# Storing the last channel of a spectrum in two halves of images, and a new order at the start

### What is the reference?

```python
# x: (64 images, 3 channels, 224, 224) float32
f = jnp.fft.fftshift(jnp.fft.fft2(images))          # fftshift over all four axes
f = (f * mask)[:, :, cy - 96:cy + 96, cx - 96:cx + 96]
power = jnp.abs(f)
ps = power.reshape(B, C, 192 * 192)[:, :, idx].reshape(B, C, 16, BIN)   # idx: sorted by radius
tokens = ps.transpose(0, 2, 1, 3).reshape(B, 16, C * BIN) @ W.T + b     # 16 rings -> 16 tokens of 192
h = concat([cls, tokens], 1) + positions                                # 64 x 17 x 192
h = layernorm(h + causal_attention(h))
h = layernorm(h + ffn(h))     # attention without mask, then 8 experts (top 2 of a gate), hidden 768, gelu
```

### What was edited?

The record of each channel is laid out anew: two halves of 32 images, each with both signs side by side (256 B a half), in the SBUF buffer and in the table. The last channel is stored as two halves, the first as soon as 40 of the 48 groups have their roots, the second behind the last root. The ring stage reads the new layout: VectorE joins the signs of a step in four instructions of 192 columns each, where it had two of 384.
At the start the first image group is loaded ahead of the DFT matrix and of two index tables, and VectorE does both folds of that group. Ahead of the inversion stand six fillers, where there were three.

```diff
-    R = power[0:FREQ].rearrange("p u (k s b) -> p u k s b", s=2, b=BATCH)
+    R = power[0:FREQ].rearrange("p u (k a s b) -> p u a k s b", a=2, s=2, b=HALF_BATCH)
...
     def program_sync(sp):
-        sp.dma_start(dft[:, :], dft_in).then_inc(dft_in_s, 16)
...
+        def half_of(half):
+            part = slice(half * 2 * HALF_BATCH, (half + 1) * 2 * HALF_BATCH)
+            p = PASSES - 1
+            for rows, cols in ((all_but_one, slice(0, FREQ)), (last_row, slice(0, FREQ - 1)), (last_row, slice(FREQ - 1, FREQ))):
+                sp.dma_start(records[rows, cols, p, part],
+                             power[rows, p % R_BUFS].rearrange("p (k e) -> p k e", k=FREQ)[:, cols, part]).then_inc(stored[p], 16)
...
         for g in range(Y_RING):
             load(g, g)
+            if g == 0:
+                sp.dma_start(dft[:, :], dft_in).then_inc(dft_in_s, 16)
         load_constants(sp)
...
         for c in range(CHANNELS):
             sp.dma_start(wt[:, c], w_tok[:, c]).then_inc(wt_in, 16)
+        sp.wait_ge(root_done, GROUPS - HALF_GROUPS)
+        half_of(0)
         sp.wait_ge(root_done, GROUPS)
-        part_of(PASSES - 1, 0, FREQ, all_but_one)
-        part_of(PASSES - 1, 0, FREQ, last_row)
+        half_of(1)
...
         def step(t, j):                                   # GpSimd, spectrum
-            if not isinstance(t, int) or t < GROUPS:
+            if isinstance(t, int) and t == 0:
+                pool.wait_ge(fold_done, 1)
+            elif not isinstance(t, int) or t < GROUPS:
                 fold_group(t, j)
...
         fold_odd(0, 0)                                    # VectorE, spectrum
+        dve.tensor_tensor(fold[:, 0, 0], img[:, 0, 0], img[:, 0, 1], ALU.add).then_inc(fold_done, 1)
...
             for half in range(2):                         # VectorE, rings
-                kept = rows[:, j % RING, half, :].rearrange("p (d b) -> p d b", b=BATCH)
-                other = scaled[:, j % SCALED, half, :].rearrange("p (d b) -> p d b", b=BATCH)
-                last = dve.scalar_tensor_tensor(out=points[:, j % SWAPPED].rearrange("p c s h b -> p (c s) h b")[:, :, half, :],
-                                                in0=kept, scalar=swaps[:, 1, bass.ds(2 * n + half, 1)], in1=other,
-                                                op0=ALU.mult, op1=ALU.add)
+                kept, other = [buf.rearrange("p (c a s b) -> p c a s b", c=CHANNELS, a=2, s=2)
+                               for buf in (rows[:, j % RING, half, :], scaled[:, j % SCALED, half, :])]
+                for a in range(2):
+                    last = dve.scalar_tensor_tensor(out=points[:, j % SWAPPED, :, :, half, a * HALF_BATCH:(a + 1) * HALF_BATCH],
+                                                    in0=kept[:, :, a], scalar=swaps[:, 1, bass.ds(2 * n + half, 1)],
+                                                    in1=other[:, :, a], op0=ALU.mult, op1=ALU.add)
...
-        busy_work(pe, W, psum[:, 6, :], 3)
+        busy_work(pe, W, psum[:, 6, :], 6)
         pe.wait_ge(numbers_set, 1)
...
         def load_constants(sp):
+            sp.dma_start(rank_row[:, :], a["rank_row"]).then_inc(index_in, 16)
+            sp.dma_start(swaps[:, :, :], a["swaps"]).then_inc(index_in, 16)
...
-            eng.wait_ge(stored[-1], 32)
+            eng.wait_ge(stored[-1], 96)
...
         def _(sp):
-            sp.dma_start(rank_row[:, :], a["rank_row"]).then_inc(index_in, 16)
-            sp.dma_start(swaps[:, :, :], a["swaps"]).then_inc(index_in, 16)
             spec[0](sp)
```

More of the change, by code:

```diff
@@ L27 @@
 RECORD = CHANNELS * 2 * BATCH
+HALF_BATCH = BATCH // 2
+PARTS = 2 * CHANNELS
 PATCHES = 2
@@ L154 @@
 PASS_GROUPS = GROUPS // PASSES
+HALF_GROUPS = PASS_GROUPS // 2
 PASS_ENDS = [PASS_GROUPS * (p + 1) for p in range(PASSES)]
@@ L339, in root @@
             act.wait_ge(root_room, g + 1)
-            out = R[:, bass.ds(g // PASS_GROUPS % R_BUFS, 1), :, :, bass.ds(g % PASS_GROUPS * G_IMGS, G_IMGS)]
-            act.activation(out.rearrange("p u k s i -> p (u s) i k"), ss[:, j % SS_RING], ACT.Sqrt
+            out = R[:, bass.ds(g // PASS_GROUPS % R_BUFS, 1), bass.ds(g // HALF_GROUPS % 2, 1), :, :,
+                    bass.ds(g % HALF_GROUPS * G_IMGS, G_IMGS)]
+            act.activation(out.rearrange("p u a k s i -> p (u a s) i k"), ss[:, j % SS_RING], ACT.Sqrt
                            ).then_inc(root_done, 1)
@@ L417, in tokens_of_rings @@
     ends_scaled = in_normed[:, 0:2 * RECORD].rearrange("p (t e n) -> p t e n", t=2, e=2)
-    patch = in_normed[:, 2 * RECORD:4 * RECORD].rearrange("p (t c s b) -> p t c s b", t=2, c=CHANNELS, s=2)
+    patch = in_normed[:, 2 * RECORD:4 * RECORD].rearrange("p (t d s b) -> p t d s b", t=2, d=PARTS, s=2)
     tok = x_all[:, 0:BINS // 2, :]
@@ L459, in program_sync @@
             sp.dma_start(table[RECORDS + t * P:RECORDS + (t + 1) * P, :],
-                         patch[:, t % 2].rearrange("p c s b -> p (c s b)")).then_inc(patch_stored[t % 2], 16)
+                         patch[:, t % 2].rearrange("p d s b -> p (d s b)")).then_inc(patch_stored[t % 2], 16)
         ones = a["all_ones"].rearrange("(h p) n -> h (p n)", h=2)[:, 0:xT.shape[2]]
@@ L590, in scale_ends @@
             for e in range(2):
-                act.activation(ends_scaled[:, t % 2, e, :].rearrange("p (c b) -> p c b", c=CHANNELS),
-                               ends(t)[:, e, :].rearrange("p (c s b) -> p c s b", c=CHANNELS, s=2)[:, :, 1, :],
+                act.activation(ends_scaled[:, t % 2, e, :].rearrange("p (d b) -> p d b", d=PARTS),
+                               ends(t)[:, e, :].rearrange("p (d s b) -> p d s b", d=PARTS, s=2)[:, :, 1, :],
                                ACT.Identity, scale=swaps[:, 0, 2 * STEPS + 2 * t + e, None]).then_inc(ends_scaled_done, 1)
@@ L601, in step @@
             for half in range(2):
-                last = act.activation(scaled[:, j % SCALED, half, :].rearrange("p (c s b) -> p c s b", c=CHANNELS, s=2),
-                                      rows[:, j % RING, half, :].rearrange("p (c s b) -> p c s b", c=CHANNELS, s=2
+                last = act.activation(scaled[:, j % SCALED, half, :].rearrange("p (d s b) -> p d s b", d=PARTS, s=2),
+                                      rows[:, j % RING, half, :].rearrange("p (d s b) -> p d s b", d=PARTS, s=2
                                                                            )[:, :, ::-1, :], ACT.Identity,
@@ L648, in join_ends @@
                     out=patch[:, t % 2, :, e, :],
-                    in0=ends(t)[:, e, :].rearrange("p (c s b) -> p c s b", c=CHANNELS, s=2)[:, :, 0, :],
+                    in0=ends(t)[:, e, :].rearrange("p (d s b) -> p d s b", d=PARTS, s=2)[:, :, 0, :],
                     scalar=swaps[:, 1, 2 * STEPS + 2 * t + e, None],
-                    in1=ends_scaled[:, t % 2, e, :].rearrange("p (c b) -> p c b", c=CHANNELS),
+                    in1=ends_scaled[:, t % 2, e, :].rearrange("p (d b) -> p d b", d=PARTS),
                     op0=ALU.mult, op1=ALU.add).then_inc(patch_done, 1)
```

### What did one profiled run look like?

One profiled execution on the slowest core, in us unless ns is written; L12 is line 12 of the kernel. 1 busy time (PEld: TensorE's weight loads), 2 busy tenths in 40 slices (PEclk: granted clock), 3 DMA queues, 4 the chain that ended last, 5 costly groups with the idle time before them and its releaser, 6 DMA issues. The chain is left out here.

```text
span 874.8 us, 16725 instructions
## 1 busy us (share of the span) xinstructions
PE 748.2 (86%) x5833; PEld 640.5 (73%) x5834; DVE 523.5 (60%) x970; ACT 433.3 (50%) x840; POOL 452.7 (52%) x371
## 2 busy tenths in 40 slices
PE   5999999999999801587886888799999998999996
PEld 4888888888888701586885778777757675999995
DVE  3899999999999703244544435459868764222223
ACT  1777777777787821243434424324233321555551
POOL 4578777787777514755675667400053033444420
PEclk9999999999999955789996899799999997999998
DMA  9845448854687466534443444320000474111103
GB/s 237 221 116 143 125 132 225 225 176 123 187 224 221 185 177 178 164 111 127 121 140 109 127 136 127 108 75 3 3 0 2 161 218 135 51 54 51 48 24 119
DMA packets 72986, 111.71 MB, mean 128 GB/s; under 512 B 8391, under 2 KB 52396, under 8 KB 72556
## 3 DMA queue, kind: packets, MB, share of 16 engines
q1 hardware_dynamic: 60014, 75.66, 30.6%
q0 software_dynamic: 11776, 34.62, 13.8%
q10 hardware_dynamic: 1152, 0.84, 0.3%
HBM read 91.04 MB, written 20.06 MB: 127 GB/s over the span
## 5 line engine op out<-in xcount | busy, mean ns | idle before, releaser
L551 PE MATMUL psum<-power,tT 128*128 128x192 f32 x864 | 168.7, 354 | 83.8 <-DVE tT L663 60.5
L551 PEld LDWEIGHTS psum<-power,tT 128*128 128x128 f32 x864 | 156.2, 208 | 93.2 <-issue 71.5
L492 POOL DMA_INDIRECT rows<-power_table,rank_row x144 | 147.2, 1022 | 102.8 <-issue 40.6
L295 PE MATMUL ps<-dft,fold 112*112 112x97 f32 x1536 | 169.7, 265 | 19.2 <-POOL fold L262 10.9
L295 PEld LDWEIGHTS ps<-dft,fold 112*112 112x112 f32 x1536 | 164.0, 179 | 27.8 <-DVE folded L367 15.3
L269 POOL TENSOR_TENSOR ss<-uv 97x388 f32<-97x388 f32 x96 | 119.5, 1266 | 77.9 <-ACT uv L335 77.9
L663 DVE SCALAR_TENSOR_TENSOR tT<-rows,swaps,scaled 128x384 f32<-128x384 f32 x144 | 81.2, 612 | 89.0 <-PE psum L551 37.6
L602 ACT ACTIVATE scaled<-rows,swaps 128x384 f32<-128x384 f32 x144 | 77.9, 605 | 65.0 <-DMA rows<-power_table,rank_row 48.4
L367 DVE TENSOR_TENSOR folded<-ps,far 112x388 f32<-112x388 f32 x192 | 98.6, 554 | 17.6 <-ACT far L323 17.6
L262 POOL TENSOR_TENSOR fold<-img 112x896 f32<-112x896 f32 x48 | 102.0, 2125 | 12.4 <-DMA img<-in_x 7.4
L384 DVE TENSOR_TENSOR uv<-ps,odd 97x388 f32<-97x388 f32 x192 | 98.6, 555 | 14.3 <-ACT odd L328 12.7
(11 more groups left out here) (175 smaller groups left out, 883.5 us busy)
## 6 DMA issues: line engine op xcount, KB each, us to landing
img<-in_x SPq DMA_DIRECT2D x48, 784.0 KB, 5.2
power_table<-power SPq DMA_DIRECT2D x16, 576.0 KB
power<-in_w_tok SPq DMA_DIRECT2D x3, 1728.0 KB, 10.3
power_table<-power SPq DMA_DIRECT2D x1, 4656.0 KB
power<-in_w SPq DMA_DIRECT2D x8, 579.0 KB, 7.8
power<-in_w SPq DMA_DIRECT2D x4, 1152.0 KB, 10.8
rows<-power_table,rank_row POOLq DMA_INDIRECT x144
expert_inputs<-normed SPq DMA_DIRECT2D x3, 288.0 KB, 2.4
```

Source lines behind the costliest of these rows:

```text
L295: last = pe.matmul(ps1[0:HALF, j % 2, i, col:col + FREQ], fold[:, j // UPG % FOLD_RING, part, x0:x0 + HALF], dft[:, part * FREQ:(part + 1) ...
L492: pool.indirect_dma_start(out=rows[:, j % RING, half, :], out_offset=None, in_=table[0:RECORDS if j < PLAIN else ROWS, :], in_offset=bass. ...
L551: last = pe.matmul(ps[:, q % 2, 0:DIM], points[:, j % SWAPPED, c, s].rearrange("p h b -> p (h b)"), wt[:, c, s, chunk, :], start=(chunk == ...
```

### How fast was the old version?

| | us |
|---|---|
| median of 3 runs (lowest, highest) | 881.49 (880.05, 882.3) |
| the profiled execution, and its span | 876.64, 874.8 |
| busy in the span: PE, DVE, ACT, POOL | 748.2, 523.5, 433.3, 452.7 |
| the joining of two signs on VectorE (line 663), 144 of 128x384, one | 0.612 |
| the gathers on GpSimd (line 492), 144, one, without the 0.30 us between them | 1.022 |
| idle before the matmuls of the ring stage (line 551), most of it until line 663 | 83.8 |

### Faster or slower?

Run time went down by 0.73%.

| | before | after |
|---|---|---|
| median of the timed runs, us | 880.27 (23 runs, 874.2 to 883.35) | 874.48 (23 runs, 867.46 to 886.0) |
| ratio to before, 95% interval | | 0.9927 (0.9904 to 0.995) |
| the profiled execution, its span, us | 876.64, 874.8 | 868.4, 866.5 |

The kernel is 0.73% faster, 6.4 us of 880.3 with an interval of 4.4 to 8.5 us. 871.5 us was forecast. The ratio and its interval leave out two slow runs of the kernel after (882.13 and 886.0 us).

What follows compares the result with a forecast made beforehand. The prediction put the 23.8 us wait for the last channel's store wholly on the path and held the spectrum stage bound by TensorE; -7 - 2.5 - 2.5 + 2 = -10 gave 871.5 us, range 862 to 882.

Steps and rivals of the forecast that it cites:

- The shorter wait: Between last root and VectorE going on: the 23.8 us wait shrinks by about 7 us, second half 15, queueing 2.
- a bound by bytes: Last channel's second half, stored behind the last root: if bytes decide, about 11 us (9 plus a landing of 2).
- one by packets: Last channel's second half, stored behind the last root: if packets decide, about 20 us, as it has as many packets.
- queueing behind weights and first half: Before the last root: token weights and first half need some 30 us of DMA, just about fit; 2 us charged.
- the 356 GB/s: DMA rate seen at the token weights, issued at about 281 us; at it the weights take 15 us.
- The forecast's danger: Last channel's store: 256 B packets take twice 31 ns, halves 37 us each, kernel about 905 us; slower given 0.14.
- The start: First image group: earlier load and VectorE fold of 1.1 us let TensorE start some 2.5 us sooner; -2.5 us.
- The step that failed: Spectrum stage: bounded by TensorE, it moves with TensorE's start, some 2.5 us sooner.
- The inversion: Three more fillers fill 2.6 of 3.2 us idle; 36 matmuls (7.12 us at half clock) at full clock save 2.5 us.
- The joins: Ring stage: four joins of 192 columns take 1.5 us a step instead of 1.2; 2 us charged.
- its 0.3 us a step: Ring stage: extra join time per step, most of it hidden because steps come every 3.1 us.

### Why was the prediction right, and which terms were off?

The main cause of the gain is that half of the last channel's bytes leave under the last groups of the spectrum, so that every engine waits less for the store behind the last root: 16.83 us instead of 23.79. With the last channel stored whole behind the last root, and all else as changed (but the last row of 97 packets, stored at once), the wait was 23.64 us and the ratio to the kernel before 1.0036, against 0.9927 for the full change. The smaller records are no gain by themselves: with both halves behind the last root the wait was 32.10 us and the ratio 1.0087.

**The shorter wait, forecast -7 us: measured -6.96 us.** The size was right, its two parts were not, and that they add up is luck. The forecast took 15 us for the second half, midway between a bound by bytes (11 us) and one by packets (20 us), and 2 us for queueing behind weights and first half. Nothing queued: the DMA engines were nearly idle (0.05 of their time) for the last 6.9 us before the last root. The weights had gone faster than forecast: the 356 GB/s came from a window in which the transfer only began, and from 284 us on they moved at 435 GB/s in the same kernel. The half itself took 16.8 us. At full rate a packet of 256 B took 20 ns and one of 512 B 31 ns, so 582 packets for each of 16 engines are 11.6 us (an estimate). But from the last root the sync queue was taken by the 9,312 packets until 325.6 us, 14.6 us, about as long as for the whole channel with as many packets and twice the bytes (15.4 us). Only then did the small stores of the last row go out, which landed at 327.6. The 16 landings of the 9,312 packets came between 321.1 and 326.2 us, those of the whole channel, its last row among them, between 326.4 and 334.2 us. The whole channel ends 8 us after its issue, the half 2 us after it.

Whether issuing sets its own pace of 1.5 ns a packet, or is held up by the DMA engines, stays open. Four halves, in three kernels, issued to idle or nearly idle engines held the queue for 13.97 to 13.99 us; the first half, issued behind the token weights, held it for 22.79 us, so busy engines do hold it up. And in the second half the first landing came 4.5 us before the issue ended, which a steady pace shared evenly by 16 engines wouldn't give.

The Trainium skill, "DMA: Bandwidth & Descriptors", section "Why small descriptors are slow (HBM only)", gives a fixed overhead of about 3 cycles for each packet, 11 cycles for one of 256 B. By the same rule 512 B take 19, an estimate of 0.58 for the ratio; the traces show 20 to 31 ns, 0.65, and agree roughly. Its "Specifications" want 512 B or more for full rate and say that below this the engines read, modify and write. The rate here was indeed lower, 206 against 263 GB/s; whether anything was read and modified no run shows. The forecast's danger, packets of 256 B twice as slow as those of 512 B and 905 us, did not come: at full share one took 20 ns, two thirds of the larger one.

**The start, forecast -2.5 us: measured -1.11 us at the last root.** TensorE did start 2.28 us sooner. The step that failed is that the spectrum stage, held to be bound by TensorE, moves with it in full. The fifth image group is loaded behind some thirty small constants; it was issued at 24.6 us and landed at 29.5, and TensorE, now earlier, waited 1.31 us for its fold. With that load ahead of the constants that wait was gone and the last root came 1.01 us sooner, in a single execution.

**The inversion, forecast -2.5 us: measured -2.23 us.** TensorE was idle for 3.23 us ahead of the 36 matmuls, and for 0.66 us with six fillers; the granted clock in them rose from 0.57 to 0.85 of the full level and they took 4.89 us instead of 7.12. With the six fillers alone the kernel had a ratio of 0.9971 (0.9941 to 1.0001), the inversion took 4.61 us, and the fillers right behind it gave about 1.0 us of that back (6.74 instead of 5.76 us, at a lower clock); in the kernel after they took 6.39 us. The clock is one of two levels at a time, 1.2 or 2.4 GHz; a mean of 0.85 says that part of the matmuls still ran at the lower one.

**The joins, forecast +2 us: mis-sized, measured +4.3 us.** With the layout and its four joins alone the kernel was 0.49% (0.18 to 0.80%) slower, so the 2 us lie at the low end of the interval. That it is the number of instructions and not the layout is shown by four joins in the old layout: 0.91% (0.58 to 1.23%) slower. The 144 instructions more cost VectorE 18.2 us of busy time in all (99.4 instead of 81.2), 126 ns each. The forecast let all but 2 us of its 0.3 us a step hide, because the steps come every 3.1 us and the joins of one take 1.5. Why more shows than that is argued and not shown. A step is a chain of gather, scaling, join and matmuls with waits in both directions: in the kernel before TensorE waited 60.5 us for joins (42.2 of them in one wait across the last store, the other 18.3 in the stage), VectorE 37.6 us for TensorE, and GpSimd 36.1 us for joins before it gathered on. A longer link in such a chain can show in part even when its engine is half idle. Ring stages of six traces with four joins took 243.7 to 247.2 us, those of two with two joins 242.9 and 236.2; the single traces scatter too much to give the size, the timed runs give it.

The Trainium skill, "VectorE: DVE Perf Modes", section "Side-by-side: where the cycles go for N=2048 bf16", puts about 150 cycles of start and decoding on a bf16 instruction at 0.96 GHz, an estimate of 156 ns. The fp32 joins here agree roughly: 126 ns more busy time for each further instruction, and 210 ns by the durations of single ones (two of 411 ns against one of 612), which overlap.

Together: -6.96 - 1.11 - 2.23 + 4.3 = -6.0 us, where the timed runs say -6.4 (-8.5 to -4.4). Three terms are from single traces and the fourth has an interval of 1.6 to 7.0, so an agreement this close is partly luck. Against the forecast of -10 us the start lacks 1.4 us and the joins 2.3. The forecast's range reached up to 882 us and so would have held no change at all as well. The profiled pair shows -8.3 us of span, with only 0.75 us more in the rings, 3.0 us more in the attention layers and 1.7 us less at the end. Those last two aren't tied to the change: the attention layers took 139.6 us in three of the eight kernels profiled, 141.0 in two and 142.6 to 142.8 in three, among these one in which only the fillers behind them differed from the kernel before. In the kernel after, the granted clock fell to 0.56 there for about 3 us:

```profile
614.00:617.00 3.00, 1.41 (x22) 0.83 (x11) 2.97 (x6) 1.88 (x5) 0.00 (x0) 1.00 0.00 0
617.00:620.00 3.00, 3.00 (x40) 2.70 (x41) 1.19 (x3) 0.45 (x2) 0.00 (x0) 0.56 0.00 0
620.00:623.00 3.00, 3.00 (x34) 2.77 (x36) 0.00 (x0) 0.00 (x0) 0.00 (x0) 0.87 0.00 0
```

It follows a stretch in which TensorE (the first pair) was busy for 1.41 of 3 us, but the kernel before kept its full clock between 610 and 630 us, with TensorE busy for 1.41 of 3 us there too (622 to 625). Why it falls in some executions only is open.

### What carries over to other kernels?

Where everything waits for a store, send what is ready earlier, but price the rest by what the split leaves alike: here half of the bytes still had all of the packets, and the wait fell by 29%, not by half. The readers of a layout that makes such a split possible may pay for it, here with twice the joins, and an engine that is half idle in a chain of engines didn't take more instructions for nothing. An earlier start moves a stage only as far as the next load in the queue allows, so look for the first load behind the constants as well as for the first one.

### What did the runs show of the hardware?

- A store of 9,312 packets (96 rows of 97) kept the next store waiting on the sync queue for 13.98 us at 256 B and 14.61 us at 512 B, almost the same for half of the bytes, when the DMA engines were idle; behind the token weights it was 22.79 us.
- Packets of 256 B were not slower than those of 512 B: 20 ns against 31 ns a packet and engine at full share, 206 against 263 GB/s.
- The end of such a store is uneven. With the whole channel the share of the DMA engines fell from 0.75 at 328 us to 0.18 at 332, and the last landing was at 334.2; the second half's 9,312 packets landed between 321.1 and 326.2 us.
